# First norm two batches ahead, the sums' transfers ahead of the stack loads, TensorE side blocks regrouped

## What was changed

The tables of side work and the order of SyncE's transfers are changed; the same operations are done.

- The first norm (statistics, aggregate, power, negate_mean, normalise) for batch b + 2 runs in steps 36 to 47 of batch b, where it ran for batch b + 1 in steps 2 to 10. That of batch 1 runs before the first body. The transposes move from steps 8 to 11 to steps 0 to 3, and the first projections from steps 12 to 16 to steps 4 to 12.
- SyncE's order at the start of a body was: x, stack 2, stack 3, output and sums of the last group, residual, reciprocals. It is: stack 2, output and sums, the first swap for rope, reciprocals, stack 3, and later residual and x.
- The side blocks of TensorE (qk, wo, v) stand in other steps, mostly even ones; in the list FILLS_AT the steps of a group have 4, 3, 3, 2, 4, 3, 4, 3, 4, 2, 5 and 2 max fills.
- rope of the first half starts at step 6 in place of 14; the values for the next batch's first group are laid out at the end of the body, in place of step 44.
- The increments of a semaphore that nobody waits for (passed) are dropped on all engines.

```diff
@@ -112,11 +112,11 @@
 SIDE = {
-    7: ("mx", 0), 8: ("xt", 0), 9: ("xt", 1), 10: ("xt", 2), 11: ("xt", 3),
-    12: ("qk", 0), 13: ("qk", 1), 14: ("qk", 2), 15: ("wo", 0), 16: ("qk", 3), 18: ("wo", 1), 19: ("mx", 0),
-    21: ("wo", 2), 24: ("wo", 3), 25: ("tq", 0), 27: ("qk", 4), 28: ("ff", 0), 29: ("qk", 5), 30: ("tq", 1),
-    31: ("mx", 0), 32: ("qk", 6), 33: ("qk", 7), 34: ("ff", 1), 35: ("tq", 2), 36: ("v", 0), 37: ("ff", 2),
-    38: ("v", 1), 39: ("tq", 3), 40: ("v", 2), 41: ("ff", 3), 42: ("v", 3), 43: ("mx", 0),
+    0: ("xt", 0), 1: ("xt", 1), 2: ("xt", 2), 3: ("xt", 3), 4: ("qk", 0), 7: ("mx", 0), 8: ("qk", 1),
+    10: ("qk", 2), 12: ("qk", 3), 16: ("wo", 0), 19: ("mx", 0), 20: ("wo", 1), 22: ("wo", 2), 24: ("wo", 3),
+    26: ("tq", 0), 28: ("qk", 4), 29: ("ff", 0), 30: ("tq", 1), 31: ("mx", 0), 32: ("qk", 5), 33: ("ff", 1),
+    34: ("qk", 6), 35: ("tq", 2), 36: ("qk", 7), 37: ("ff", 2), 38: ("v", 0), 39: ("tq", 3), 40: ("v", 1),
+    41: ("ff", 3), 43: ("mx", 0), 44: ("v", 2), 46: ("v", 3),
 }
@@ -124,42 +124,40 @@
 VECTOR_SIDE = {
-    2: [(0, "stats", 0), (1, "stats", 1), (2, "stats", 2), (2, "stats", 3)],
-    3: [(0, "stats", 4), (0, "stats", 5), (1, "stats", 6), (1, "stats", 7)],
-    4: [(0, "aggr", 0), (1, "aggr", 1)], 5: [(0, "sums", 1)], 6: [(0, "shift", 0)], 11: [(0, "scale", 1)],
-    15: [(LAST_SLOT, "add", 0)],
-    16: [(0, "row_stats", 0), (1, "row_stats", 1), (2, "row_aggr", 0)],
-    18: [(3, "add", 1)],
-    19: [(0, "shift_rows", 0), (0, "row_stats", 2), (1, "row_stats", 3), (2, "row_aggr", 1)],
-    21: [(LAST_SLOT, "add", 2)],
-    22: [(0, "shift_rows", 1), (1, "row_stats", 4), (2, "row_stats", 5), (3, "amax", 0), (4, "row_scale", 0)],
-    23: [(0, "row_aggr", 2)], 24: [(3, "add", 3)],
-    25: [(0, "row_stats", 6), (1, "row_stats", 7), (LAST_SLOT, "quantT", 0)],
-    26: [(0, "amax", 1), (1, "row_scale", 1), (2, "shift_rows", 2), (2, "row_aggr", 3)],
-    28: [(0, "shift_rows", 3), (3, "finish", 0)], 31: [(0, "sums", 0)],
-    30: [(0, "amax", 2), (1, "row_scale", 2), (3, "quantT", 1)],
-    34: [(0, "amax", 3), (1, "row_scale", 3), (3, "finish", 1)],
-    35: [(LAST_SLOT, "quantT", 2)], 37: [(LAST_SLOT, "finish", 2)],
-    39: [(LAST_SLOT, "quantT", 3)], 41: [(LAST_SLOT, "finish", 3)], 45: [(0, "scale", 0)],
+    5: [(0, "sums", 1)], 11: [(0, "scale", 1)], 16: [(3, "add", 0)],
+    17: [(0, "row_stats", 0), (1, "row_stats", 1), (2, "row_aggr", 0)],
+    20: [(0, "shift_rows", 0), (3, "add", 1)],
+    21: [(0, "row_stats", 2), (1, "row_stats", 3), (1, "row_aggr", 1)],
+    22: [(3, "add", 2)], 23: [(0, "amax", 0), (1, "row_scale", 0)],
+    24: [(0, "shift_rows", 1), (1, "row_stats", 4), (2, "row_stats", 5), (3, "add", 3)],
+    25: [(0, "row_aggr", 2), (1, "row_stats", 6), (2, "row_stats", 7)],
+    26: [(0, "row_aggr", 3), (LAST_SLOT, "quantT", 0)], 27: [(0, "amax", 1), (1, "row_scale", 1)],
+    28: [(0, "shift_rows", 2), (1, "shift_rows", 3)], 29: [(LAST_SLOT, "finish", 0)], 30: [(3, "quantT", 1)],
+    31: [(0, "amax", 2), (1, "row_scale", 2)], 33: [(0, "sums", 0), (LAST_SLOT, "finish", 1)],
+    35: [(0, "amax", 3), (1, "row_scale", 3), (LAST_SLOT, "quantT", 2)],
+    36: [(0, "stats", 0), (1, "stats", 1), (2, "stats", 2), (3, "stats", 3)], 37: [(LAST_SLOT, "finish", 2)],
+    38: [(0, "stats", 4), (1, "stats", 5), (2, "stats", 6), (2, "stats", 7)], 39: [(LAST_SLOT, "quantT", 3)],
+    40: [(0, "aggr", 0), (1, "aggr", 1)], 41: [(LAST_SLOT, "finish", 3)], 42: [(0, "shift", 0)],
+    45: [(0, "scale", 0)],
 }
...
 SCALAR_SIDE = {
-    7: [(1, "norm", 0), (2, "norm", 1)], 8: [(1, "norm", 2), (2, "norm", 3)], 9: [(1, "norm", 4), (2, "norm", 5)],
-    10: [(1, "norm", 6), (2, "norm", 7)],
+    44: [(1, "norm", 0), (2, "norm", 1)], 45: [(1, "norm", 2), (2, "norm", 3)], 46: [(1, "norm", 4), (2, "norm", 5)],
+    47: [(1, "norm", 6), (2, "norm", 7)],
 }
 for j_ in range(4):
-    SCALAR_SIDE[21 + 4 * j_] = [(1, "rows", 2 * j_), (2, "rows", 2 * j_ + 1)]
-    SCALAR_SIDE[24 + 4 * j_] = [(0, "scaled", 2 * j_), (1, "scaled", 2 * j_ + 1), (2, "quant", j_)]
+    SCALAR_SIDE[22 + 4 * j_] = [(1, "rows", 2 * j_), (2, "rows", 2 * j_ + 1)]
+    SCALAR_SIDE[25 + 4 * j_] = [(0, "scaled", 2 * j_), (1, "scaled", 2 * j_ + 1), (2, "quant", j_)]
 SCALAR_SIDE = {at(t): x for t, x in SCALAR_SIDE.items()}
-POOL_SIDE = {5: [("power", 0)], 18: [("power2", 0)], 21: [("power2", 1)], 25: [("power2", 2)], 27: [("power2", 3)],
-             30: [("join", 0)], 36: [("join", 1)], 39: [("join", 2)], 43: [("join", 3)]}
+POOL_SIDE = {19: [("power2", 0)], 23: [("power2", 1)], 27: [("power2", 2), ("power2", 3)], 31: [("join", 0)],
+             35: [("join", 1)], 39: [("join", 2)], 41: [("power", 0)], 43: [("join", 3)]}
 POOL_SIDE = {at(t): x for t, x in POOL_SIDE.items()}
...
 ROPE_HALF = 4 * ROPE_OPS
-ROPE_AT = {(0, 1): [0, 0, 2, 2, 2, 3, 2, 3, 2, 3, 2, 3], (0, 2): [2, 2] + [0] * (NC - 2),
-           (1, 2): [0] * 6 + [2, 2, 2, 1, 2, 1], (1, 3): [2, 2, 2, 1, 2, 2, 2, 1, 2, 1, 1, 0]}
+ROPE_AT = {(0, 0): [0] * 6 + [2, 2, 2, 1, 2, 2], (0, 1): [2, 1, 2, 2, 2, 1, 2, 2, 1, 1, 1, 0],
+           (1, 2): [0] * 6 + [2, 2, 2, 1, 2, 2], (1, 3): [2, 1, 2, 2, 2, 1, 2, 2, 1, 1, 1, 0]}
 assert all(sum(sum(v) for k, v in ROPE_AT.items() if k[0] == h) == ROPE_HALF for h in range(2))
@@ -173,6 +171,7 @@
         self.b, self.tail, self.ahead, self.used_before = b, tail, ahead, used_before
+        self.second = b + 2 < B
@@ -363,11 +360,9 @@
-                sp.sem_inc(passed, 1)
...
@@ -436,39 +426,42 @@
             def run(body):
                 b = body.b
-                if body.ahead and body.tail:
-                    load_x(b + 1)
                 if body.tail:
                     load_stack(b, 2)
-                    load_stack(b, 3)
                     move_out(b - 1, 3)
-                    load_residual(b - 1)
-                    spread_recips(b - 1, 1)
                 if body.ahead:
                     swap_pairs(b + 1, 0, 0, 0, body.emptied("qk", 0))
+                if body.tail:
+                    spread_recips(b - 1, 1)
+                    load_stack(b, 3)
+                if body.ahead:
                     swap_pairs(b + 1, 0, 0, 1, body.emptied("qk", 1))
                     store_parts(b + 1, 0, 0, 0)
                     swap_pairs(b + 1, 0, 1, 0, body.emptied("qk", 2))
+                if body.tail:
+                    load_residual(b - 1)
+                if body.second:
+                    sp.wait_ge(side_ready, body.used("xt", 3) + 1)
+                    load_x(b + 2)
+                if body.ahead:
                     store_parts(b + 1, 0, 0, 1)
                     swap_pairs(b + 1, 0, 1, 1, body.emptied("qk", 3))
                     store_parts(b + 1, 0, 1, 0)
-                move_out(b, 0, body if body.tail else None)
-                if body.ahead:
                     store_parts(b + 1, 0, 1, 1)
                     load_stack(b + 1, 0)
+                move_out(b, 0, body if body.tail else None)
                 move_out(b, 1)
                 if body.ahead:
                     swap_pairs(b + 1, 1, 0, 0, body.emptied("qk", 4))
-                if body.ahead:
-                    swap_pairs(b + 1, 1, 0, 1, body.emptied("qk", 5))
                     load_stack(b + 1, 1)
                 if body.tail:
                     store_out(b - 1, 0)
                 if body.ahead:
+                    swap_pairs(b + 1, 1, 0, 1, body.emptied("qk", 5))
+                spread_recips(b, 0)
+                if body.ahead:
                     store_parts(b + 1, 1, 0, 0)
                     swap_pairs(b + 1, 1, 1, 0, body.emptied("qk", 6))
-                spread_recips(b, 0)
                 if body.tail:
                     store_out(b - 1, 1)
                 if body.ahead:
@@ -775,8 +768,8 @@
             def affine(body, kind, n):
-                if kind == "norm" and body.ahead:
-                    normalise(body.b + 1, n)
+                if kind == "norm" and body.second:
+                    normalise(body.b + 2, n)
                 elif kind == "rows" and body.tail:
@@ -813,6 +806,8 @@
             empty("mx", 0, len(PROLOGUE), 0, 0)
+            for s in range(SB):
+                normalise(1, s)
             run(FIRST)
@@ -959,12 +952,12 @@
                 b = body.b
-                if kind == "stats" and body.ahead:
-                    statistics(b + 1, n)
-                elif kind == "aggr" and body.ahead:
-                    aggregate(b + 1, n)
-                elif kind == "shift" and body.ahead:
-                    negate_mean(b + 1)
+                if kind == "stats" and body.second:
+                    statistics(b + 2, n)
+                elif kind == "aggr" and body.second:
+                    aggregate(b + 2, n)
+                elif kind == "shift" and body.second:
+                    negate_mean(b + 2)
                 elif kind == "sums" and (n == 0 or body.tail):
@@ -1020,6 +1013,10 @@
```

(18 more changed lines are left out.)

## What the kernel has to compute

```python
def layernorm(x): return (x - mean(x)) / sqrt(var(x) + 1e-5)       # over the 256 columns

q, k, v = (split_heads(layernorm(x) @ W.T) for W in (Wq, Wk, Wv))   # 16 heads of 16
q, k = rope(q, pos), rope(k, pos)
score = where(causal, einsum('bqd,bkd->bqk', q, k), -inf)
x = x + merge_heads(softmax(score / sqrt(16)) @ v) @ Wo.T

lhs = layernorm(x)
lhs_scale = maximum(amax(abs(lhs), -1), 1e-12) / 127                # per row
rhs_scale = maximum(amax(abs(rhs), 0), 1e-12) / 127                 # per column
x = x + int32_dot(int8(lhs / lhs_scale), int8(rhs / rhs_scale)) * lhs_scale * rhs_scale
```

## Where the time went without the edit

| what | before |
|---|---|
| median of 3 runs | 1491.71 us (1486.98 to 1499.35) |
| the profiled execution's own time | 1491.35 us |
| its span in the trace | 1489.6 us |
| TensorE matmul (PE) busy | 1265.1 us (85%) |
| VectorE (DVE) busy | 977.9 us (66%) |
| ScalarE (ACT) busy | 889.0 us (60%) |
| GpSimd (POOL) busy | 798.3 us (54%) |
| mean granted TensorE clock | 0.938 of full speed |
| HBM | 75 GB/s over the span |

### One profiled run, no edit

One profiled execution on the slowest core, in us unless ns is written; L12 is line 12 of the kernel. 1 busy time (PEld: TensorE's weight loads), 2 busy tenths in 40 slices (PEclk: granted clock), 3 DMA queues, 4 the chain that ended last, 5 costly groups with the idle time before them and its releaser, 6 DMA issues.

```text
span 1489.6 us, 23300 instructions
## 1 busy us (share of the span) xinstructions
PE 1265.1 (85%) x8032; PEld 544.5 (37%) x8064; DVE 977.9 (66%) x1951; ACT 889.0 (60%) x1985; POOL 798.3 (54%) x822
## 2 busy tenths in 40 slices
PE   4478989798997989798997989988997989979844
PEld 2223334243442434243342434333442434424212
DVE  4087656668775686767776777767676677757514
ACT  2107656566775576565766666655765666746743
POOL 3782758247661858338581668528681476611212
PEclk9759999899998999999999999999998999989986
DMA  4355162812754164711736145621727127440130
GB/s 134 88 113 97 51 135 70 175 33 61 150 121 97 51 117 110 168 30 55 158 96 138 50 82 135 144 65 47 151 72 175 33 62 151 95 93 1 49 69 29
DMA packets 82404, 139.67 MB, mean 94 GB/s; under 512 B 11120, under 2 KB 63600, under 8 KB 76144
## 3 DMA queue, kind: packets, MB, share of 16 engines
q1 hardware_dynamic: 79216, 137.66, 40.5%
q10 hardware_dynamic: 3072, 0.53, 0.2%
HBM read 77.86 MB, written 34.08 MB: 75 GB/s over the span
## 4 chain that ended last, share of the span: by engine, by line
PE 45%; DVE 15%; ACT 13%; DMA 12%; POOL 7%; SPq 4%; issue 3%; ACTq 1%; POOLq 0%; DVEq 0%
PE o_bank L559 11%; PE scores L541 10%; DVE maxima L841 8%; PE max_bank L577 8%; DMA sums<-o_raw 7%; ACT probs L706 7%; PE side_bank L596 5%; PE side_bank L611 4%; SPq L399 4%; POOL parts L1110 3%; PE side_bank L601 3%; DMA k_scratch<-parts 2%; DMA stack_k<-k_scratch 2%; PE max_bank L574 2%; ACT xn L769 2%
## 5 line engine op out<-in xcount | busy, mean ns | idle before, releaser
L841 DVE TENSOR_REDUCE maxima<-max_bank 128x1 f32<-128x512 f32 (+4 forms) x1248 | 757.6, 642 | 353.6 <-PE max_bank L577 345.9
L706 ACT ACTIVATE probs<-scores 128x512 f32<-128x512 f32 (+3 forms) x1536 | 694.4, 495 | 366.0 <-PE scores L541 345.3
L541 PE MATMUL scores<-stack_q,stack_k 98*128 98x512 bf16 (+3 forms) x1536 | 502.2, 334 | 36.2 <-ACT probs L706 31.0
L577 PE MATMUL max_bank<-stack_k,stack_q 96*128 96x512 bf16 (+3 forms) x1536 | 464.0, 339 | 19.9 <-DVE maxima L841 16.2
L1135 POOL TENSOR_SCALAR_AFFINE_SELECT probs<-probs 128x512 f32<-128x512 f32 x256 | 163.4, 638 | 529.5 <-ACT probs L706 529.2
L559 PE MATMUL o_bank<-probs,v_unit 128*32 128x512 f32 (+3 forms) x3072 | 335.8, 510 | 6.3 <-ACT o_raw L716 4.1
L541 PEld LDWEIGHTS scores<-stack_q,stack_k 98*128 98x128 bf16 x1536 | 148.6, 98 | 338.3 <-ACT probs L706 228.0
L574 PE MATMUL max_bank<-mask,ident_b 128*128 128x128 bf16 (+1 forms) x704 | 171.0, 243 | 80.5 <-DVE maxima L841 66.3
L577 PEld LDWEIGHTS max_bank<-stack_k,stack_q 96*128 96x128 bf16 x1536 | 151.4, 100 | 157.7 <-DVE maxima L841 79.3
L574 PEld LDWEIGHTS max_bank<-mask,ident_b 128*128 128x128 bf16 x736 | 73.0, 99 | 150.1 <-DVE maxima L841 109.7
L559 PEld LDWEIGHTS o_bank<-probs,v_unit 128*32 128x32 f32 x3072 | 61.1, 108 | 132.9 <-ACT probs L706 67.2
(11 more groups left out here) (75 smaller groups left out, 1112.4 us busy)
## 6 DMA issues: line engine op xcount, KB each, us to landing
q_scratch<-parts SPq DMA_DIRECT2D x32, 384.0 KB, 2.6
k_scratch<-parts SPq DMA_DIRECT2D x32, 384.0 KB, 2.5
stack_q<-q_scratch SPq DMA_DIRECT2D x32, 384.0 KB, 6.3
stack_k<-k_scratch SPq DMA_DIRECT2D x32, 384.0 KB, 8.8
xt<-x SPq DMA_DIRECT2D x8, 1024.0 KB, 6.6
swapped<-raw_q SPq DMA_DIRECT2D x64, 128.0 KB, 3.6
swapped<-raw_k SPq DMA_DIRECT2D x64, 128.0 KB, 2.8
stack_q<-q_scratch SPq DMA_DIRECT2D x32, 256.0 KB, 6.8
```

The lines of the kernel that those rows point to most:

```text
L541: nc.tensor.matmul(scores[step % RING][:, 0:w], stack[1][g][0:STACK + 2, i, P * kb:P * (kb + 1)], stack[0][g][0:STACK + 2, i, q0:q0 + w], ...
L577: last = nc.tensor.matmul(bank[:, i, :], stack[0][g][0:STACK, h0 + i, P * qb:P * (qb + 1)], stack[1][g][0:STACK, h0 + i, k0:k0 + kw], star ...
L706: nc.scalar.activation(probs[ci % PROB_TILES][:, i, 0:w], scores[step % RING][:, 0:w], ACT.Exp, scale=float(DK) ** -0.5).then_inc(exp_done, 1)
L841: nc.vector.tensor_reduce(maxima[:, part, qb, h0:h0 + heads], bank, AX.X, ALU.max)\
```

## A guess before measuring

TensorE was taken as close to its limit inside a body, with a hole at body starts on the path that sets the end. 1491.7 - 63 (hole) + 4 (first norm) = 1433 us, range 1405 to 1465.

## On the chip

The edit saved 8.6% of the run time.

The kernel after takes 1366.23 us (median of 4, 1363.42 to 1367.6) against 1495.53 us for the kernel before on the same chip: ratio 0.914, 95% interval 0.909 to 0.919.

A forecast was written before the change was run, and what follows sets the result against it.

The forecast's parts named there:

- The wait for the sums goes, because they land before VectorE asks for them.: At body starts: with one stack ahead, the sums land some 4 us before VectorE asks, ending its 71.9 us wait.
- The wait costs 9 to 11 us at each body's start; counted as 9 times 7, or 63 us.: TensorE's idle time plus half clock at the start of seven bodies, on the path that sets the end; 63 us saved.
- the hole: At a body's start VectorE waits for the last group's sums, max fills stop and TensorE idles; 9 to 11 us.
- The 2 us of clock: In the 5 us after TensorE's idle time at a body's start, about 2 us more lost at half clock.
- "The regrouped side blocks I count as nothing.": Side blocks moved to other steps of the bodies: no gain or loss, 0 us in the sum.
- Some comes back as waits for rope and for the norm's pieces.: GpSimd's earlier rope and the norm's pieces at a body's end return some time, so 9 us a body is counted.
- The norm of batch 1, now before the first body, adds 4 us.: Before the first body: 8 norm pieces of 0.49 us on ScalarE add 4 us.

## Afterwards

### Why the prediction was wrong

The prediction of 1433 us had the right direction, and the kernel took 1366.2 us. The cause of the 129 us is not one but three parts, of which the prediction counted one. A body is one batch's share of the pipeline, 48 steps. Built up on the kernel before (1491.5 to 1495.8 us), and compared by medians: with the order of the transfers alone 1447.8 us, 44 less; with the rows' chain (output projection, row statistics, int8 product) in its new steps as well 1403.0, another 45; and with the first norm two batches ahead and the first half's qk blocks, rope and swaps early as well 1362.5, another 40. That last is the whole change but for the late qk and v blocks, whose move gave nothing (1366.2). In the mean of five bodies, a body's idle TensorE time fell from 17.0 to 4.9 us and its busy time from 154.3 to 147.8.

- **The wait for the sums goes, because they land before VectorE asks for them.** Right: the wait fell from 71.9 to 15.3 us, all of it at the end.
- **The wait costs 9 to 11 us at each body's start; counted as 9 times 7, or 63 us.** Right mechanism, and right in size for the hole, but too large for the order of the transfers, to which it was given. That order alone gave 43.7 us, and put back alone it cost 48.3, so 6 to 7 us in each body. The 2 us of clock were well read: the same 172 matmuls took 26.29 us of TensorE's time with the hole and 24.42 at full clock. What was missing is what the early sums do to another transfer: stack 3 now runs while the row maxima go to their place, and TensorE's wait for them grew from 2.9 to 18.0 us. Only with the third part is the hole closed: in steps 6 to 14 TensorE was idle 8.5 us a body, 3.3 with the new order alone, and 1.5 in the kernel after. These 7 us and the clock's 1.9 make about 9, by estimate.
- **"The regrouped side blocks I count as nothing."** This is the step that failed, by some 85 us (45 for the rows' chain and 40 for the first norm with the first qk blocks). The windows of before that were read stop at 637 us, where the hole ends. TensorE's idle time behind them was not added up: of 17.9 us in a body, 5.4 lay in steps 18 to 26, where VectorE had five pieces of the rows' chain among the reductions of the five max fills (scores that VectorE reduces to each row's maximum) of step 22, and ScalarE held its exponentials for their result. The rows' chain moved alone gave 46.8 us, and put back alone it cost 36.6. The other 40 us came from the first qk blocks' new place, where TensorE has work while it waits for the row maxima.
- **What the regrouping was not.** With the heavy wo blocks of TensorE put back in their old steps the kernel took 1367.6 us, and with the late qk and v blocks put back 1362.5, both as fast as the kernel after. TensorE's blocks need not stand in steps with four or five fills. In the rows' chain the trace puts the cost on VectorE's small pieces and on ScalarE's pieces that wait for them. These two, and the small blocks tq and ff, which moved by a step, were not tried apart.
- **Some comes back as waits for rope and for the norm's pieces.** GpSimd did wait longer for the swaps, 132.9 us against 69.3, but TensorE's wait for its masks is 5.7 us in the whole span. Steps 42 to 2 grew by 2.8 us, and steps 2 to 6 by 1.6, because work moved there; steps 6 to 38 lost more.
- **The norm of batch 1, now before the first body, adds 4 us.** Right: ScalarE's eight pieces take 4.04 us just ahead of its first exponentials, which begin at 117.6 us in place of 114.2. The copy of o_bank in the first body's step 6 came 6.4 us later (136.01 against 129.63 us), with the transposes and the first qk block now ahead of it as well; the same copy of the second body came 3.5 us earlier (276.48 against 279.98), because the first body had become 9.9 us shorter.
- **The first norm two batches ahead** brought no time by itself: with it, but the first qk blocks still in steps 12 to 17, the kernel took 1413.6 us against 1403.0 without. It lets the transposes stand in steps 0 to 3 and so the first qk blocks in 4 to 12, where they cover the row maxima's transfer: the kernel without them waited 29.0 us for it in all and had 4.8 us of idle TensorE in steps 6 to 14 of a body, the kernel after 12.4 and 1.9. In those steps lies what this part gave, 6.3 us a body: 3.3 us of idle time, and a clock of 1.00 in place of 0.88 to 0.94, with which TensorE was busy 3.0 us less. Steps 14 to 26 became shorter only because the blocks have left them. The blocks, rope with its swaps, and the increments dropped were not tried apart.

### What to carry to other kernels

When one hole is found, add up the idle time of the limiting engine over a whole period and find what ends each piece: here the hole was half of it, and most of the rest stood in stretches that looked 84 to 95% busy. Small pieces of an in-order engine belong in the steps where its main work is light, and so do those of the engine that waits for their result; where the limiting engine's own blocks stand mattered only where they cover a wait. An earlier transfer moves the big one behind it onto something else: look which small transfer will now share the DMA engines with it, and give the limiting engine work for that time.

### What the runs showed of the hardware that was not expected

- An 8 KB transfer issued by ScalarE, so on another queue than SyncE's loads, took 11.22 us from its issue while a stack of 1.57 MB and the residual of 1.05 MB were moving, and 1.9 to 2.9 us by the median of each kernel. The residual is not needed for it: in the kernel after, the residual is issued 11.5 us behind the small transfer, which still took 9.6 to 11.7 us in five bodies. The Trainium skill (DMA: Bandwidth & Descriptors, "Queues, rings and completion order") says that a DMA engine takes turns between the queues that have work, a packet at a time. That turn-taking did not keep the small transfer from a wait of about the stack's own time (its last pieces landed 10.6 to 12.8 us after their issue); no run here shows why.
- The hole at a body's start cost little more than TensorE's idle time. In the stretch that holds it TensorE stood idle for 9.1 of 35.3 us, and its clock went to 0.50, one half of 2.4 GHz. The clock as such cost 1.9 us, where the stretch's mean clock of 0.86 would give 4.9 us by estimate, because in the last 5 us of the hole, all at 0.50, TensorE was not busy at all.
